# Second attention: order of the exponentials, the output sum and P times V

## What was changed

In the second attention ScalarE takes the first eight exponentials of tile t + 1 ahead of the copy of the turned rows of tile t + 2, and the other eight where all sixteen stood. TensorE multiplies the first four of ten blocks of P by V ahead of the queries and the other six behind them. VectorE adds the output projection to x ahead of the second maxima instead of behind them. The first attention keeps its order, written through the same new functions.

```diff
@@ -654,11 +654,22 @@
                     act.activation(pT[:, 4 * g:4 * g + 4, :].rearrange("p c n -> p (c n)"), bank[5 + g][:, :],
                                    ACT.Copy).then_inc(T["pt"], 1)
 
+                def exps(t, n, g):
+
+                    u = par(1)
+                    act.wait_ge(T["mx"], 2 * n + 3 + g)
+                    for h in range(8 * g, 8 * g + 8):
+                        ins = act.activation(sc[u][:, h * S2:(h + 1) * S2], sc[u][:, h * S2:(h + 1) * S2],
+                                             ACT.Exp, bias=mx[u][:, h:h + 1])
+                    return ins
+
                 def step(t):
                     n = t + NT * l
                     if on(t, 0):
                         need(act, T["pv_mm"], n)
                         transposed(n, 0)
+                    if l == 1 and on(t, 1):
+                        ins = exps(t, n, 0)
                     if on(t, 2):
                         act.wait_ge(T["xt_mm"], n + 3)
                         act.activation(xT[:, :, :].rearrange("p c n -> p (c n)"), bank[4][:, 0:D],
@@ -679,18 +690,12 @@
                                 ins = act.activation(qT[:, c, :], bank[4][:, c * P:(c + 1) * P],
                                                      ACT.Identity, bias=bq4[:, c:c + 1], scale=DH ** -0.5)
                         ins.then_inc(T["q"], 1)
-                    if on(t, 1):
+                    if l == 0 and on(t, 1):
                         u = par(1)
-                        if l == 0:
-                            act.wait_ge(T["sub"], n + 2)
-                            ins = act.activation(sc[u], sc[u], ACT.Exp)
-                        else:
-                            for h in range(H):
-                                if h % 8 == 0:
-                                    act.wait_ge(T["mx"], 2 * n + 3 + h // 8)
-                                ins = act.activation(sc[u][:, h * S2:(h + 1) * S2], sc[u][:, h * S2:(h + 1) * S2],
-                                                     ACT.Exp, bias=mx[u][:, h:h + 1])
-                        ins.then_inc(T["p"], 1)
+                        act.wait_ge(T["sub"], n + 2)
+                        act.activation(sc[u], sc[u], ACT.Exp).then_inc(T["p"], 1)
+                    if l == 1 and on(t, 1):
+                        exps(t, n, 1).then_inc(T["p"], 1)
                     if on(t, -1):
                         act.wait_ge(RT["xt_mm"], n)
                         act.activation(xrT[:, :, :].rearrange("p c n -> p (c n)"), bank[4][:, 0:D],
@@ -821,6 +826,20 @@
                                           sc[u][:, c * P:(c + 1) * P], ident[:, :])
                     mm.then_inc(T["pt_mm"], 1)
 
+                def weigh(t, n, lo, hi):
+
+                    if lo == 0 and t in (0, 1):
+                        pe.wait_ge(KV["v_bd"], PC * (t + 1) if l == 0 else 2 * B * PC)
+                    for c in range(lo, hi):
+                        if c in (0, 4, 8):
+                            pe.wait_ge(T["pt"], 3 * n + c // 4 + 1)
+                        rows = P if c < PC - 1 else LASTROWS
+                        cols = 3 * VC if c < PC - 1 else 2 * VC
+                        mm = pe.matmul(bank[7][:, HEAD0[c] * VC:HEAD0[c] * VC + cols], pT[0:rows, c, :],
+                                       vbd[l][0:rows, batch(t, 0) * PC + c, 0:cols],
+                                       start=(c == 0), stop=(c == PC - 1), skip_group_check=True)
+                    return mm
+
                 def step(t):
                     n = t + NT * l
                     u = par(0)
@@ -872,6 +891,9 @@
                         pe.transpose(bank[5][:, 0:P], sc[u][:, 8 * P:9 * P], ident[:, :])
                         pe.transpose(bank[5][0:LASTROWS, P:2 * P], sc[u][:, 9 * P:9 * P + LASTROWS],
                                      ident[:, :]).then_inc(T["pt_mm"], 1)
+                    if l == 1 and on(t, 0):
+                        need(pe, T["x"], n)
+                        weigh(t, n, 0, 4)
                     if on(t, 2):
 
                         pe.wait_ge(T["xt"], n + 3)
@@ -880,21 +902,12 @@
                                 mm = pe.matmul(bank[4][:, m * P:(m + 1) * P], W["Wq"][:, c, m * P:(m + 1) * P],
                                                xT[:, c, :], start=(c == 0), stop=(c == KC - 1))
                         mm.then_inc(T["q_mm"], 1)
+                    if l == 0 and on(t, 0):
+
+                        need(pe, T["x"], n)
+                        weigh(t, n, 0, 4)
                     if on(t, 0):
-
-                        need(pe, T["x"], n)
-                        if isinstance(t, int) and t in (0, 1):
-
-                            pe.wait_ge(KV["v_bd"], PC * (t + 1) if l == 0 else 2 * B * PC)
-                        for c in range(PC):
-                            if c in (0, 4, 8):
-                                pe.wait_ge(T["pt"], 3 * n + c // 4 + 1)
-                            rows = P if c < PC - 1 else LASTROWS
-                            cols = 3 * VC if c < PC - 1 else 2 * VC
-                            mm = pe.matmul(bank[7][:, HEAD0[c] * VC:HEAD0[c] * VC + cols], pT[0:rows, c, :],
-                                           vbd[l][0:rows, batch(t, 0) * PC + c, 0:cols],
-                                           start=(c == 0), stop=(c == PC - 1), skip_group_check=True)
-                        mm.then_inc(T["pv_mm"], 1)
+                        weigh(t, n, 4, PC).then_inc(T["pv_mm"], 1)
                     if on(t, 2):
 
                         if l == 0 and isinstance(t, int) and t == -2:
@@ -1259,6 +1272,14 @@
                     dve.tensor_reduce(mx[u][:, 8 * g:8 * g + 8], s3[:, 8 * g:8 * g + 8, :], AX.X,
                                       ALU.max, negate=(l == 1)).then_inc(T["mx"], 1)
 
+                def attended(t, n):
+
+                    dve.wait_ge(T["wo_mm"], n)
+                    if l == 1:
+                        dve.wait_ge(TL["x_bias"], t)
+                    xt_ = x[:, bass.ds(t - 1, 1), :].rearrange("p a n -> p (a n)")
+                    dve.tensor_tensor(xt_, bank[7][:, 0:D], xt_, ALU.add).then_inc(T["x"], 1)
+
                 def step(t):
 
 
@@ -1285,6 +1306,8 @@
                     if on(t, -2):
                         dve.wait_ge(RT["lg_mm"], m)
                         dve.tensor_tensor(lg[:, 0:ne], bank[4][:, 0:ne], rb[l][:, 0, :], ALU.add).then_inc(RT["lg"], 1)
+                    if l == 1 and on(t, -1):
+                        attended(t, n)
                     if on(t, 1):
                         maxima(n + 1, par(1), 1)
                     if on(t, -2):
@@ -1294,14 +1317,8 @@
                     if l == 1 and on(t, -3):
                         dve.wait_ge(TL["ohr"], t - 2)
                         dve.tensor_reduce(rk[:, 0:1], ohr1, AX.X, ALU.add).then_inc(TL["rank"], 1)
-                    if on(t, -1):
-
-                        dve.wait_ge(T["wo_mm"], n)
-                        if l == 1:
-                            dve.wait_ge(TL["x_bias"], t)
-                        dve.tensor_tensor(x[:, bass.ds(t - 1, 1), :].rearrange("p a n -> p (a n)"),
-                                          bank[7][:, 0:D], x[:, bass.ds(t - 1, 1), :].rearrange("p a n -> p (a n)"),
-                                          ALU.add).then_inc(T["x"], 1)
+                    if l == 0 and on(t, -1):
+                        attended(t, n)
                     if l == 1 and on(t, 3):
                         combine(t + 3, 2)
                     if on(t, -2):
```

## The program it belongs to

```python
def _L1_xattn_ref(query, key, value, mask, Wq, bq, Wk, bk, Wv, bv, Wo, bo):
    B, S, D_K = 2, 512, 16
    ...
    q = _split_heads(query @ Wq.T + bq)
    k = _split_heads(key @ Wk.T + bk)
    v = _split_heads(value @ Wv.T + bv)
    scores = jnp.einsum('bhqd,bhkd->bhqk', q, k) / math.sqrt(D_K)
    scores = jnp.where(mask[:, None, :, :] == 0, -1000000000.0, scores)
    p_attn = jax.nn.softmax(scores, axis=-1)
    x = jnp.einsum('bhqk,bhkd->bhqd', p_attn, v)
    ...
    return x @ Wo.T + bo

x = x + _L0_xattn_ref(_layernorm(x), ctx, ...)
x = x + _L0_ffn_ref(_layernorm(x), ...)
x = x + _L1_xattn_ref(_layernorm(x), ctx, ctx, mask, ...)
x = x + _L1_ffn_ref(_layernorm(x), ...)
```

## Baseline

| what | value |
|---|---|
| median of 3 runs | 807.26 us (805.87 to 807.29) |
| the profiled execution's own time | 800.87 us |
| its span | 798.7 us |
| PE busy | 735.3 us (92%) |
| DVE busy | 450.0 us (56%) |
| ACT busy | 323.1 us (40%) |
| exponentials of the second attention, first and last start | 449.8 and 585.6 us |

### Its profile

How to read it: one execution, slowest core, us unless ns; L and a number is a source line. 1 busy time by engine, 2 the same in 40 slices (tenths; PEclk the granted TensorE clock), 3 DMA queues, 4 the chain that set the end, 5 groups by cost and what they waited for, 6 DMA issues and landing times.

```text
span 798.7 us, 15595 instructions
## 1 busy us (share of the span) xinstructions
PE 735.3 (92%) x4580; PEld 596.4 (75%) x4581; DVE 450.0 (56%) x1644; ACT 323.1 (40%) x999; POOL 307.0 (38%) x331
## 2 busy tenths in 40 slices
PE   8799999899999899999994898999885999999994
PEld 4688888756666688888883577777772999999993
DVE  2789898544974544334433789998865232323231
ACT  1344545322222255555542577778840222122210
POOL 1243434100001455555543787762102243443422
PEclk9999999799999999999997999999986999999998
DMA  7523333330000455555693346775203456655540
GB/s 207 175 93 114 132 120 99 119 119 20 21 14 15 102 163 161 164 159 164 150 136 109 85 110 182 220 222 147 66 28 134 148 184 199 207 165 187 191 128 2
DMA packets 63571, 103.02 MB, mean 129 GB/s; under 512 B 20049, under 2 KB 42017, under 8 KB 63252
## 3 DMA queue, kind: packets, MB, share of 16 engines
q1 hardware_dynamic: 52244, 72.88, 29.0%
q0 software_dynamic: 10976, 27.22, 13.9%
q10 hardware_dynamic: 288, 2.10, 0.7%
HBM read 82.83 MB, written 22.07 MB: 131 GB/s over the span
## 4 chain that ended last, share of the span: by engine, by line
PE 72%; DVE 17%; DMA 3%; issue 3%; POOL 2%; ACT 2%; SPq 0%; DVEq 0%; POOLq 0%
PE bank L1146 10%; PE bank L1089 10%; PE bank L1159 10%; PE bank L894 7%; PE bank L1014 7%; PE bank L1102 5%; DVE U L1376 5%; PE bank L1061 4%; PE bank L880 3%; DVE mx L1259 3%; PE bank L1080 3%; PE bank L820 2%; DVE X L1250 2%; ACT U L691 1%; POOL R L569 1%
## 5 line engine op out<-in xcount | busy, mean ns | idle before, releaser
L594 POOL DMA_INDIRECT U<-normed,idx_all x95 | 90.5, 953 | 159.5 <-DVE idx_all L1493 92.3
L1089 PE MATMUL bank<-R,U 128*128 x380 | 98.2, 381 | 0.0
L1146 PE MATMUL bank<-X,R 128*128 128x128 f32 x736 | 86.9, 277 | 0.0
L1146 PEld LDWEIGHTS bank<-X,R 128*128 128x128 f32 x736 | 85.1, 194 | 0.1
L1159 PE MATMUL bank<-R,X 128*128 x368 | 83.1, 379 | 0.0
L1611 DVE TENSOR_TENSOR U<-U,bank 128x128 f32<-128x128 f32 x95 | 27.3, 287 | 85.0 <-ACT U L739 84.8
L569 POOL DMA_INDIRECT R<-expert_out,slot x64 | 61.9, 967 | 34.5 <-issue 17.0
L1159 PEld LDWEIGHTS bank<-R,X 128*128 128x128 f32 x368 | 68.2, 190 | 8.4
L1089 PEld LDWEIGHTS bank<-R,U 128*128 128x128 f32 x380 | 64.8, 190 | 5.4 <-issue 0.2
L691 ACT ACTIVATE U<-U,mx 128x77 f32<-128x77 f32 x256 | 65.5, 351 | 0.4 <-DVE mx L1259 0.4
L581 POOL TENSOR_TENSOR U<-U,mx 128x1232 f32<-128x1232 f32 x16 | 36.0, 2250 | 73.4 <-DVE mx L1259 73.4
(11 more groups left out here) (199 smaller groups left out, 1526.0 us busy)
## 6 DMA issues: line engine op xcount, KB each, us to landing
R<-in_w SPq DMA_DIRECT2D x23, 1024.0 KB
R<-in_gu SPq DMA_DIRECT2D x8, 1024.0 KB, 6.4
R<-in_w SPq DMA_DIRECT2D x32, 256.0 KB
expert_out<-U SPq DMA_DIRECT2D x48, 128.0 KB
expert_out<-xr SPq DMA_DIRECT2D x47, 128.0 KB
normed<-xr SPq DMA_DIRECT2D x32, 128.0 KB, 1.7
R<-in_down SPq DMA_DIRECT2D x8, 512.0 KB, 3.7
x<-X SPq DMA_DIRECT2D x16, 128.0 KB
```

The costliest lines, as they stand in the source:

```text
L594: pool.indirect_dma_start(xg0[i % NXG], None, xn_d[0], bass.IndirectOffsetOnAxis(idx_all[:, i:i + 1], 0)).then_inc(EX[0]["gath"][i % NXG], 16)
L1089: mm = pe.matmul(bank[2 + u][:, 0:2 * F0], xgT0[u][:, c, :], gu_w[:, c, bass.ds(e, 1), :].rearrange("p a n -> p (a n)"), start=(c == 0), s ...
L1146: mm = pe.matmul(bank[1 + 2 * v + f // 4][:, (f % 4) * P:(f % 4 + 1) * P], w1_of[v][:, c, f * P:(f + 1) * P], xgT1[v][:, c, :], start=(c = ...
```

## Forecast, written ahead of the run

The prediction took a loop through VectorE and TensorE to bound each tile of the second attention. From 807.26 us, 14 waits of 0.35 us added 4.9 us, less perhaps 0.5 us: 811.5 us, range 806.5 to 815.0.

## On the chip

Change in run time: +2.2%.

The kernel after took 822.07 us (median of 10 runs, 817.34 to 828.5), the kernel before in the same comparison 804.54 us (800.05 to 808.55). The ratio is 1.0221, with a 95% interval of 1.018 to 1.0262: slower by about 17.8 us. The forecast was 811.5 us with a range up to 815.0, some 4 us above the 807.26 us that it started from. The two profiled executions took 827.71 us (after) and 800.87 us (before), 26.8 us apart, so differences read between these two profiles add up to more than the 17.8 us of the medians.

What follows compares the result with a forecast made beforehand.

Steps and rivals of the forecast that it cites:

- The loop: Second attention: a loop through VectorE and TensorE sets the time per tile, and the change takes no work out of it.
- The added wait: Second attention, each tile: TensorE stands about 0.35 us for the turned rows' copy, held behind eight early exponentials on ScalarE.
- the sum: Second attention: 14 tiles at 0.35 us give 4.9 us, less perhaps 0.5 us at the last tiles.
- The way to the other side: Second attention: products absorb the later copy, half of 14 x 0.72 us returns, time 802 us; chance of faster 0.16.
- the removed wait of 0.72 us: TensorE's wait for exponentials before the next tile's transposes, second attention; said to go, but to lie beside the loop.

## Looking back

### Why the prediction was wrong in size

The main cause of the slowdown is the place of the early exponentials in ScalarE's order. They wait for the first maxima, and the copy of the next tile's turned rows stands behind them, so TensorE waits ahead of the queries. With these exponentials moved behind the copies (and not early in the step ahead of tile 0), and both other parts of the change kept, the kernel took 803.61 us, ratio 0.9982 (0.9943 to 1.002). With the exponentials ahead of the copies, and everything else as in that kernel, it took 819.9 us, ratio 1.0148. The change as made took 822.07 us, ratio 1.0221. A good part of its 17.8 us came through TensorE's clock: with idle products in TensorE's waits, which left a tile at 9.55 us, the kernel took 813.34 us, ratio 1.0077, so about 11.6 us came back (6.0 to 17.3 by the ends of the intervals), and the mean granted clock of a run was 0.953 to 0.968 instead of 0.937 to 0.955.

- The loop: the prediction said that the time per tile is set by VectorE up to the first maxima and by TensorE from there to the end of P times V, and that no work leaves this loop. No work left it: the wait for the exponentials ahead of the transposes went, and TensorE waited longer for the logits instead, 1.03 us in the step shown against 0.23 before. But between the maxima and the queries the chain after the change runs over ScalarE, with 2.11 us of exponentials and 0.27 us of the copy.
- The added wait: it forecast that the copy of the turned rows would come behind eight exponentials and TensorE would stand about 0.35 us for it, after the first part of P times V had hidden the rest. Measured: 0.34 us. With P times V whole it was 1.17 us and the kernel took 841.63 us, so the hiding was real too. The Trainium skill says in "Perfetto Trace Analysis", under "Tensor Engine Instruction (MATMUL, LD_WEIGHTS)", that ScalarE and VectorE take their instructions strictly first in, first out. By that rule a ready copy waits behind an exponential that is not ready; the trace agrees, as TensorE began to turn the rows at 524.97 us and the copy started at 526.82, right behind the eighth exponential.
- The step that failed is the sum: 14 tiles with an added wait of 0.35 us each, 4.9 us, and so a rise of some 4 us where 17.8 were measured. As a price of the tiles at full clock it was near. Two traced kernels had tiles of about the same length as after the change and a clock of 1.00 from 480 to 560 us (one with the idle products, one with no early exponentials in the step ahead of tile 0). In both, first to last reciprocals took 140.3 us instead of 133.9, 6.4 us more. But two terms were missing.
- Missing term one, the start: in the step ahead of tile 0 there is no product to fill the wait, and TensorE stood 5.36 us for the copy (0.47 before). From the first scores to the first reciprocals it took 23.1 us instead of 14.1; some 9 us by one pair of profiles, part of it at half clock (the queries took 2.07 us instead of 1.16, and the 14 idle products that both kernels have there 4.96 instead of 3.22). With the waits filled the same stretch took 18.7 us (449.46 to 468.12), so by estimate about half of the 9 us is the wait and half the clock.
- Missing term two, the clock: the prediction priced each wait at its length only. In the profiled run the granted clock fell to 0.50 (1.2 GHz) in stretches where the kernel before had 1.00 (2.4 GHz), and TensorE's work there took nearly twice as long: the eight query products 2.07 us instead of 1.16. Between the first and the last reciprocals that run took 149.1 us, 8.8 us more than the two kernels whose clock stayed up. What sets off such a fall is not shown: the kernel with no early exponentials in the step ahead of tile 0 had waits of the same lengths in its tiles (up to 1.15 us for the logits, 0.34 to 0.42 for the copy) and no idle products in them, and kept 1.00. The Trainium skill, "TensorE: Matmul & The Clock Gate", section "Loop structure matters more than you think", says that the loop nest decides whether the products run at the full clock; the traces agree only in part: the kernel after the change and the one with no early exponentials in the step ahead of tile 0 run the same loop from tile 0 on, and the clock fell to 0.50 at 536.8 us in the first and stayed at 1.00 from 480 to 560 us in the second.
- The way to the other side, that the removed wait of 0.72 us carried the loop in most tiles, did not come about.
- The split of P times V was taken for mere filling. It has a price of its own: with all exponentials behind the query copy again, the kernel still took 819.26 us, ratio 1.0143. The queries come behind the first part there, their copy and the exponentials follow late, and TensorE stands 1.61 us for them. Of the orders that were run, only split and early exponentials together, with the copies in front, reached the time of the kernel before. That the moved output sum costs nothing is borne out by the 803.61 us of a kernel that keeps it; it was not run alone.

### What to carry to other kernels

On an engine that works in order, look at what stands behind a moved instruction: if the moved one waits for something late, everything behind it is late too, and a short copy for TensorE should go in front. Price such a wait in the filling of the pipeline as well as in its steady state, since what hides it there may be missing at the start. Where TensorE is nearly always busy, added waits may cost more than their length, through the clock: test that by filling them with idle products and seeing whether the time comes back, and compare the granted clock over many runs, since one trace of each kernel did not settle it here.

### What was not expected of the hardware

TensorE's clock fell in the middle of the steady loop too, not only behind the long wait of 5.36 us. Ahead of the fall at about 536.8 us TensorE had stood 1.15 us for the logits and 0.34 us for the copy, much as in the tiles ahead of it, which kept 1.00. It then stayed at 0.50 for 13.6 us, over more than one tile. Longer waits did not always bring such a fall: with P times V in one piece TensorE stood about 1.2 us for the copy and 1.0 us for the logits in every tile, and the clock still stood at 1.00 from 480 to 560 us. Over 12 runs of the kernel after the mean granted clock was 0.937 to 0.955, and the times ranged from 817.34 to 828.5 us. Adding idle products made the kernel faster: 813.34 us instead of 822.07.
